# Output projection of a cross attention: from fp32 matmuls to three passes of 16-bit halves, placed behind the first scores of the next group

## Chip, cores and metric

One core of one Trainium2 chip runs the whole kernel. The metric is the device time of one execution in microseconds; the profile takes one execution apart. Engines are called TensorE (PE in the profile, its weight loads PEld), VectorE (DVE), ScalarE (ACT), GpSimd (POOL) and SyncE (SP, which here only issues DMAs).

## What is computed

A perceiver block over 4 batches: `x` is (4, 128, 128), the context (4, 2048, 128) with a mask of valid keys. Three residual steps follow each other; the change is in the first.

```python
x = x + xattn(ctx, layernorm(x), mask)      # 16 heads of 64; keys and values from context and latents
x = x + local_attn(layernorm(x))            # window of 32
x = x + moe_ffn(layernorm(x))               # 8 experts, 2 chosen
# end of xattn, per batch b:
out = einsum('bhln,bhnd->bhld', softmax(scores), v)   # 16 heads, 128 queries, 64 columns
out = out.transpose(0, 2, 1, 3).reshape(b, l, 1024)
return out @ Wout                           # Wout is (1024, 128)
```

## The kernel before

Matmuls whose operands need more than 16 bits are mostly made as three passes: an operand is kept as a high half (rounded to fp16) and a low half (what the rounding lost), and high x high, high x low and low x high are added up in PSUM (`three`, L504). The output projection of the cross attention is an exception: it multiplies fp32 operands.

**Stages.** Up to about 110 us weights are prepared, the context is normalised and turned, and the maxima of the scores are found. From 110 to about 227 us the cross attention runs. Then its tail, the local attention and the experts.

**The cross attention** loops over batches b (the first and the last written out, the two between them in a hardware loop) and over two groups g of 8 heads. A group goes over the context in chunks of 128 keys (n of them, known at run time, at least 2) with the latents as one chunk more. For a chunk TensorE computes scores (L506 to L508, two banks of 512 columns), ScalarE exponentiates (L958), GpSimd rounds the result to fp16 (L400), VectorE takes the low half (`split`, L1286), and TensorE adds the chunk's weighted keys to T1 or T2 (`values`, L684 to L686). Scores run one chunk ahead of values. The buffers of the probabilities are not doubled: the exponential waits for VectorE's split of the chunk before, GpSimd's rounding for TensorE's values of the chunk before.

**The end of a group** is finished while the next one starts. ScalarE rounds the sums T1 and T2 (`sums`, L963), VectorE takes their low half (L1292), TensorE multiplies them with the value weights (`head_values`, L642, 48 matmuls of 65 columns, into PSUM banks 6 and 7), VectorE divides by the softmax sums (`normalise`, L1269 and L1274), TensorE turns the result (`turn_heads`, L651, four fp32 transposes into bank 6), and ScalarE copies it to `oT` (`turned`, L990). After the second group of a batch all 1024 rows of `oT` are there, and `project` (L655 to L661) multiplies them with `wo_s` into bank 7: 8 fp32 matmuls, which the profile shows as 16. VectorE adds bank 7 to `xs` (`residual`, L1281).

**The order** is written out by hand for each engine in a function `batch` of its own; each engine runs its instructions in program order and waits for semaphores. On TensorE a group is: first scores, values of the latent chunk, `head_values` of the group before, the loop over chunks, the latent scores of the next group, `turn_heads`, the last values; in group 0 (from batch 1 on) `project(b - 1)` stands at the end. On VectorE a group is: `split(base + 1)`, `sums` for T2, `normalise`, the loop of splits, `split(base + n + 1)`, `sums` for T1; in group 0 `residual(b - 1)` stands at the end. ScalarE's `turned` stands behind the last exponentials of a group.

**Waits that matter here.** `head_values` waits for the remainder of the sums (`t_lo`), for `oT_copied` (bank 6 has been read) and for `x1_done` (bank 7 has been read):

```python
pe.wait_ge(s["t_lo"], 2 * q + 4)
pe.wait_ge(s["oT_copied"], q + 1)      # q = 2 * b + g
pe.wait_ge(s["x1_done"], b + 1)        # starts at 1, one more for each residual
```

GpSimd's `round_down(u)` (L394) waits, for each half, for the exponential and for the values matmul of chunk u - 1 (`pv_done`). `Wout` is loaded as the last of the first five transfers of SP (L243). GpSimd splits the experts' weights (`wide`, loaded at L261) into halves (L390, L392) before its first rounding; ScalarE waits for that (L993).

**The tail.** After batch 3, VectorE computes moments of the first three batches, `normalise(3, 1)`, the normalised rows of those batches (`rows`, L1109), and `residual(3)`. TensorE runs `head_values(3, 1)`, `turn_heads(3, 1)`, `turn_norm(0, 0)` (L734, which turns those rows) and `project(3)`.

Of the kernel before, what the change touches and what calls it, by code (L numbers as in the profile page):

```python
# [5 lines left out]
ALU = mybir.AluOpType  # L6
ACT = mybir.ActivationFunctionType
AX_X = mybir.AxisListType.X
F32 = mybir.dt.float32
# [11 lines left out]
def perceiver_block(nc, x, ctxt, mask, gains, Wq, Wkv, Wout,  # L21
# [24 lines left out]
    with ExitStack() as ctx:  # L46
# [3 lines left out]
        def sem(name):  # L50
# [61 lines left out]
        th = reg[:, 2048:3072].bitcast(F16).rearrange("p (t n) -> p t n", t=2)  # L112
        tl = reg[:, 3072:4096].bitcast(F16).rearrange("p (t n) -> p t n", t=2)
        on = reg[:, 4096:4608].rearrange("p (h d) -> p h d", h=HG)
        oT = reg[:, 4608:5632].rearrange("p (j n) -> p j n", j=NJ)
        rT = reg[0:64, 5632:5696].bitcast(F16)

        pick = reg[:, 6100:7124].bitcast(F16).rearrange("p (t k g m r d) -> p t k g m r d", t=2, k=2, g=4, m=4, r=4)
# [3 lines left out]
        rinv = sb("rinv", [128, HG], F32)  # L122
        wv = sb("wv", [128, 2, 2, H, DH + 1], F16)
        cw = sb("cw", [128, H, 2, 2], F16)
        wo_s = sb("wo_s", [128, NJ, D], F32)
        c32 = reg[:, 6100:6100 + B * 2 * H].rearrange("p (b t h) -> p b t h", b=B, t=2)
        mall = sb("mall", [128, H], F32)
        r32 = sb("r32", [128, 2, H], F32)
# [46 lines left out]


        names = """mb_turned a_trh xp_done k_clear k_block qk_split q_stacked k_stacked qk_fill va_done nb_done
            qk_32 mask_in x_in gb_in wk_in0 wk_in1 lat_scale wv_in wq_in wo_in late_in ctx_in0 ctx_in1
            const_done pool_fold fl_done cnt_done meta_done mb_done seq gt_done stat_ready rs_ready
            lat_ready fill hi lo c_done c_used ctx_rs z_ready zT_fill zT_copied slab_free q_scores q_max  # L180
            r_ready rT_done rT_copied row_set sc_ready exp_done p_ready pv_done t_hi t_lo u_done on_ready
# [52 lines left out]
        @block.sync  # L234
        def _(sp):
            sp.sem_inc(s["row_set"], 64)
            sp.dma_start(mk[:], mask_rows).then_inc(s["mask_in"], 16)
            for k in range(2):
                part = slice(k * INNER // 2, (k + 1) * INNER // 2)
                sp.dma_start(wkv_s[:, part], Wkv[:, part]).then_inc(s[f"wk_in{k}"], 16)  # L240
            sp.dma_start(wq_s, Wq).then_inc(s["wq_in"], 16)
            sp.dma_start(wkv_s[:, INNER:], Wkv[:, INNER:]).then_inc(s["wv_in"], 16)
            sp.dma_start(wo_s[:], Wout.rearrange("(j p) d -> p j d", p=128)).then_inc(s["wo_in"], 16)  # L243

            sp.wait_ge(s["meta_done"], 1)
            _, _, pairs, _ = counts(sp)
            with sp.Fori(0, B // 2) as pair:
                for par in range(2):
                    b = 2 * pair + par
                    n = pairs(b)  # L250

                    sp.wait_ge(s["slab_free"], b + 1)
                    sp.sem_inc(s["passed_sp"], 1)
                    with sp.Fori(0, n) as i:
                        sp.dma_start(raw_pairs[:, par, bass.ds(i, 1), :, :].rearrange("p o c d -> p (o c) d"),
                                     ctx_rows[bass.ds(b, 1), bass.ds(NP - 1 - i, 1), :, :, :]
                                     .rearrange("a o k c d -> (a o k) c d")).then_inc(s[f"ctx_in{par}"], 16)

            sp.wait_ge(s["slab_free"], B + 2)
            sp.wait_ge(s["c_done"], 1)  # L260
            sp.dma_start(wide, w12).then_inc(s["w_in"], 16)  # L261

            for b in range(B):
                sp.wait_ge(s["rT_copied"], b + 2)
                for k in range(4):
                    sp.dma_start(qq[127:128, k // 2, k % 2, b, :].rearrange("p (h l) -> p h l", h=H),
                                 rT[H * k:H * k + H, :]).then_inc(s["row_set"], 16)

            sp.wait_ge(s["c_done"], 1)
            sp.dma_start(rw_s, rw).then_inc(s["late_in"], 16)  # L270
            for k, w in enumerate((aWq, aWk, aWv, aWo)):
                sp.dma_start(aw[:, k, :], w).then_inc(s["late_in"], 16)
            for k, v in enumerate((abq, abk)):
                sp.dma_start(ab[:, k:k + 1], v.rearrange("(p o) -> p o", o=1)).then_inc(s["late_in"], 16)
            for k, v in enumerate((abv, abo)):
                sp.dma_start(abr[:, k, :], v.rearrange("(o d) -> o d", o=1).broadcast_to([128, 128])
                             ).then_inc(s["late_in"], 16)
            sp.wait_ge(s["ready_out"], 1)
            sp.dma_start(out_rows, xs[:]).then_inc(s["out_sent"], 16)
            sp.wait_ge(s["out_sent"], 16)  # L280
# [3 lines left out]
        def _(pool):  # L284
# [102 lines left out]
            for k, part in enumerate(WIDE):  # L387
                high, low = [p.rearrange("p t n -> p (t n)")[:, 704 * (k % 4):704 * (k % 4) + 704]
                             for p in (w1p if k < 4 else w2p)]
                pool.tensor_copy(high, wide[:, part]).then_inc(s["w_high"], 1)  # L390
                pool.wait_ge(s["w_high"], k + 1)
                pool.tensor_tensor(low, wide[:, part], high, ALU.subtract).then_inc(s["w_low"], 1)  # L392

            def round_down(u):  # L394
                for k in range(2):
# [55 lines left out]
        def _(pe):  # L451
# [203 lines left out]
            def project(b):  # L655

                pe.wait_ge(s["oT_copied"], 2 * b + 3)
                for j in range(NJ):
                    mm = pe.matmul(ps[:, UB + 1, 0:128], oT[:, j, :], wo_s[:, j, :],  # L659
                                   start=(j == 0), stop=(j == NJ - 1))  # L660
                mm.then_inc(s["xo_done"], 1)  # L661

            def scores(b, g, zT, t, u):
# [25 lines left out]
            def batch(b, first, last):  # L689
                n, off = number(b), before(b)  # L690
                for g in range(2):
                    base = 2 * (off + b) + g * (n + 1)
                    group_before = (b, 0) if g == 1 else (b - 1, 1)
                    scores(b, g, [at(zcT, 0, off), at(zcT, 1, off)], 0, base + 1)
                    if first and g == 0:
                        turn_shifts(B - 1)

                    pe.wait_ge(s["t_lo"], 2 * (2 * b + g) + 1)
                    values([at(zl, 0, b), at(zl, 1, b)], T2, base, True)
                    if g == 1 or not first:  # L700
                        head_values(*group_before)
                    if first and g == 0:

                        pe.wait_ge(s["rT_copied"], B + 1)
                    for k in range(2):

                        pe.matmul(ps[:, T1 + k, 0:2], zero2[:, 0:128], zero2[:, 128:130],
                                  start=True, stop=False, skip_group_check=True)
                    with pe.Fori(1, n) as i:
                        scores(b, g, [at(zcT, 0, off + i), at(zcT, 1, off + i)], 0, base + i + 1)  # L710
                        values([at(zc, 0, off + i - 1), at(zc, 1, off + i - 1)], T1, base + i, False)
                    if g == 0:
                        latent_scores(b, 1, base + n + 1)
                    elif not last:
                        latent_scores(b + 1, 0, base + n + 1)
                    if g == 1 or not first:
                        turn_heads(*group_before)
                    values([at(zc, 0, off + n - 1), at(zc, 1, off + n - 1)], T1, base + n, False)
                    if g == 0 and not first:
                        project(b - 1)  # L720


            pe.wait_ge(s["wo_in"], 16)
            latent_scores(0, 0, 0)
            batch(0, True, False)
            with pe.Fori(1, B - 1) as b:
# [169 lines left out]
        def _(act):  # L896
# [88 lines left out]
            def turned(b, g):  # L985

                act.wait_ge(s["oT_fill"], 2 * b + g + 2)

                act.wait_ge(s["xo_done"], b + 1)
                copy(oT[:, 4 * g:4 * g + 4, :].rearrange("p j n -> p (j n)"), ps[:, 6, :]  # L990
                     ).then_inc(s["oT_copied"], 1)

            act.wait_ge(s["w_low"], len(WIDE))  # L993
            exps(0, 0.0)
            batch(0, True, False)
            with act.Fori(1, B - 1) as b:
# [78 lines left out]
        def _(dve):  # L1075
# [202 lines left out]
            def residual(b):  # L1278
                dve.wait_ge(s["xo_done"], b + 2)
                row = xs[:, bass.ds(b, 1), :].rearrange("p o d -> p (o d)")  # L1280
                dve.tensor_tensor(row, ps[:, 7, 0:128], row, ALU.add).then_inc(s["x1_done"], 1)  # L1281

            def split(u):
                for k in range(2):
                    dve.wait_ge(s["p_hi"], 2 * u + k + 1)
# [11 lines left out]
            def batch(b, first, last):  # L1297
                n, off = number(b), before(b)
                for g in range(2):
                    base = 2 * (off + b) + g * (n + 1)  # L1300
                    split(base + 1)
                    sums(b, g, 1)
                    if g == 1 or not first:
                        normalise(*((b, 0) if g == 1 else (b - 1, 1)))
                    with dve.Fori(1, n) as i:
                        split(base + i + 1)
                    if g == 0 or not last:

                        split(base + n + 1)
                    sums(b, g, 0)  # L1310
                    if g == 0 and not first:
                        residual(b - 1)

            split(0)
            batch(0, True, False)
# [4 lines left out]
            dve.wait_ge(s["x1_done"], B)  # L1320
            moments(xs, GROUPS[0])
            normalise(B - 1, 1)
            rows(xs, 1, GROUPS[0]).then_inc(s["lat_ready"], 1)
            residual(B - 1)

# [165 lines left out]
```

## Time and profile before

| | us |
|---|---|
| median of 3 runs | 327.87 (327.36 to 328.13) |
| profiled execution, its time | 328.31 |
| its span, first to last instruction | 326.4 |
| TensorE busy | 268.5 (82%) |
| VectorE busy | 231.6 (71%) |
| ScalarE busy | 151.2 (46%) |
| GpSimd busy | 126.4 (39%) |

The mean granted clock of TensorE is 0.914 of full speed. Times in the rows below are microseconds from the span's start. A row of a timeline gives start, duration, engine, line, operation, operands and count; what stands in brackets is the idle time of that engine before the row and what ended it. Records of the same kind that follow each other are merged.

### The profile page before, as it was taken

The numbers are of one execution on the slowest core, as the hardware profiler recorded it, in microseconds if no ns is written. First come the engines' busy times: TensorE is split into PE (matmuls) and PEld (weight loads), VectorE is DVE, ScalarE is ACT, GpSimd is POOL, SyncE is SP. The second block draws the span as 40 slices with busy tenths as digits, with TensorE's granted clock in tenths as the row PEclk, the third lists the DMA queues.
The fourth block names the chain that finished last, engine by engine and source line by source line (L and its number), as shares of the span: only waits on it lengthen the run. The fifth ranks groups of instructions, "written<-read, shape, count | busy, mean of one in ns | idle before, by whom it ended". The sixth has DMA issues, their size and how long they took to land.

```text
span 326.4 us, 6717 instructions
## 1 busy us (share of the span) xinstructions
PE 268.5 (82%) x1985; PEld 144.0 (44%) x1985; DVE 231.6 (71%) x401; ACT 151.2 (46%) x271; POOL 126.4 (39%) x187
## 2 busy tenths in 40 slices
PE   1999677876778899999999999995695888569994
PEld 1645222643343335455446444643543555343553
DVE  7689789696969967566746656565359855658984
ACT  1377568102020164655455464556155876424541
POOL 7527787609600153434443545443400000011551
PEclk9999899599797999999999999998788967857999
DMA  6400010150000010000000000000000000000001
GB/s 175 149 2 17 16 34 0 34 235 2 2 2 0 2 35 20 3 2 0 0 0 0 0 2 0 2 0 0 1 3 0 2 0 2 0 0 4 0 2 32
DMA packets 6473, 6.37 MB, mean 20 GB/s; under 512 B 1456, under 2 KB 5808, under 8 KB 6320
## 3 DMA queue, kind: packets, MB, share of 16 engines
q1 hardware_dynamic: 5776, 5.78, 5.8%
q10 hardware_dynamic: 672, 0.26, 0.3%
q8 instruction: 14, 0.23, 0.3%
q14 instruction: 11, 0.09, 0.1%
HBM read 5.72 MB, written 0.26 MB: 18 GB/s over the span
## 4 chain that ended last, share of the span: by engine, by line
PE 43%; DVE 25%; issue 10%; POOL 8%; ACT 7%; DMA 2%; DVEq 1%; POOLq 1%; SPq 0%; ACTq 0%
PE ps L642 4%; PE ps L506 4%; DVE qq L1164 3%; DVE reg L1257 3%; POOL reg L400 3%; PE ps L507 3%; PE ps L508 3%; PE ps L588 3%; PE ps L684 3%; DVE reg L1286 3%; PE ps L659 3%; PE ps L591 3%; PE ps L686 2%; PE ps L685 2%; DVE reg L1292 2%
## 5 line engine op out<-in xcount | busy, mean ns | idle before, releaser
L400 POOL CAST reg<-reg 128x512 f16<-128x512 f32 x64 | 50.8, 794 | 83.1 <-PE ps L686 57.4
L1286 DVE TENSOR_TENSOR reg<-reg 128x512 f16<-128x512 f32 x64 | 44.0, 697 | 34.4 <-POOL reg L400 34.4
L906 ACT ACTIVATE qq<-ps 128x512 f16<-128x512 f32 (+5 forms) x50 | 33.4, 697 | 27.3 <-PE ps L734 9.0
L958 ACT ACTIVATE reg<-ps,reg 128x512 f32<-128x512 f32 x48 | 31.6, 687 | 23.0 <-DVE reg L1286 17.4
L906 ACT ACTIVATE reg<-ps 128x1024 f16<-128x1024 f32 (+2 forms) x24 | 18.1, 755 | 49.5 <-PE ps L557 34.9
L1257 DVE TENSOR_REDUCE reg<-ps 128x1024 f32 x24 | 28.6, 1222 | 2.6 <-PE ps L591 1.5
L588 PE MATMUL ps<-zcT,qq 128*128 x96 | 21.2, 307 | 9.2 <-DVE reg L1257 4.5
L431 POOL TENSOR_TENSOR rsl<-rsl,neghalf 128x3 f32<-128x3 f32 (+1 forms) x4 | 2.8, 706 | 60.0 <-DVE rsl L1103 60.0
L1292 DVE SCALAR_TENSOR_TENSOR reg<-ps,reg 128x1024 f16<-128x1024 f32 x16 | 19.5, 1221 | 8.3 <-ACT reg L963 8.3
L963 ACT ACTIVATE reg<-ps 128x1024 f16<-128x1024 f32 x16 | 16.4, 1025 | 17.7 <-PE ps L642 15.0
L591 PE MATMUL ps<-mkb,identb 128*128 128x512 bf16 x48 | 20.9, 435 | 0.0
L684 PE MATMUL ps<-reg,zc 128*128 128x512 f16 x48 | 18.3, 381 | 2.2 <-DVE reg L1286 2.0
L1027 ACT ACTIVATE qq<-ps,qq 128x128 f32<-128x128 f32 x64 | 18.5, 399 | 3.1 <-DVE qq L1353 3.1
L446 POOL TENSOR_TENSOR zc<-zc 128x512 f16<-128x512 f32 x10 | 11.6, 1159 | 19.7 <-ACT zc L906 19.7
L506 PE MATMUL ps<-qq,zcT 128*128 128x512 f16 (+1 forms) x48 | 18.2, 379 | 0.3 <-ACT reg L958 0.2
L588 PEld LDWEIGHTS ps<-zcT,qq 128*128 128x128 f16 x96 | 8.5, 107 | 22.4 <-DVE reg L1257 10.2
L1375 DVE TENSOR_TENSOR qq<-ps,qq 128x512 f16<-128x512 f32 x16 | 11.0, 690 | 10.3 <-ACT qq L906 10.3
L1164 DVE TENSOR_TENSOR qq<-ps,qq 128x1024 f16<-128x1024 f32 x16 | 18.3, 1217 | 0.0
L685 PE MATMUL ps<-reg,zc 128*128 128x512 f16 x48 | 18.2, 379 | 0.0
L686 PE MATMUL ps<-reg,zc 128*128 128x512 f16 x48 | 18.2, 379 | 0.0
L508 PE MATMUL ps<-qq,zcT 128*128 128x512 f16 (+1 forms) x48 | 18.2, 379 | 0.0
L507 PE MATMUL ps<-qq,zcT 128*128 128x512 f16 (+1 forms) x48 | 18.2, 379 | 0.0
(237 smaller groups left out, 633.3 us busy)
## 6 DMA issues: line engine op xcount, KB each, us to landing
reg<-in_L_ffn_w SPq DMA_DIRECT2D x1, 2112.0 KB, 9.3
raw<-in_ctx SPq DMA_DIRECT2D x6, 128.0 KB, 2.1
reg<-in_L_xattn_Wkv SPq DMA_DIRECT2D x2, 256.0 KB, 6.2
reg<-in_L_xattn_Wq SPq DMA_DIRECT2D x1, 512.0 KB, 7.2
reg<-in_L_xattn_Wkv SPq DMA_DIRECT2D x1, 512.0 KB, 8.1
wo_s<-in_L_xattn_Wout SPq DMA_DIRECT2D x1, 512.0 KB, 9.0
xs<-in_x ACTq DMA_DIRECT2D x1, 256.0 KB, 6.3
qq<-reg SPq DMA_DIRECT2D x16, 4.0 KB, 1.7
```

The source lines that it names most:

```text
L400: pool.tensor_copy(ph[:, k, :], p32[:, k, :]).then_inc(s["p_hi"], 1)
L506: pe.matmul(dst, ah, bh, start=True, stop=False)
L507: pe.matmul(dst, ah, bl, start=False, stop=False)
L508: return pe.matmul(dst, al, bh, start=False, stop=True)
L588: pe.matmul(bank[:, m * 256:m * 256 + 256], query(4 * k + 2 * j + m, 0), keys, start=m == 0, stop=False, skip_group_check=True)
L591: mm = pe.matmul(bank, identb[:, bass.ds(NP * b + NP - 1 - i, 1)].broadcast_to([128, 128]), mkb[:, None, :].broadcast_to([128, 2, 256]), s ...
L684: pe.matmul(d, z[0], ph[:, k, :], start=alone, stop=False, skip_group_check=True)
L906: return act.activation(o, i, ACT.Copy)
L958: act.activation(p32[:, k, :], ps[:, k, :], ACT.Exp, bias=bias, scale=XSCALE).then_inc(s["exp_done"], 1)
L1164: dve.tensor_tensor(o, i, high, ALU.subtract).then_inc(s["lo"], 1)
L1257: dve.tensor_reduce(mt[b % 2][:, bass.ds(i + 1, 1), 4 * k:4 * k + 4].rearrange("p o h -> p (o h)"), ps[:, w:w + 2, :].rearrange("p k (h n) ...
L1286: dve.tensor_tensor(pl[:, k, :], p32[:, k, :], ph[:, k, :], ALU.subtract).then_inc(s["p_ready"], 1)
```

## The change

`Wout` is loaded later, into a scratch region, and GpSimd splits it into two fp16 halves. ScalarE copies the turned heads as fp16, and VectorE takes their low half. The projection becomes 24 matmuls of fp16 operands. `project(b - 1)` moves from the end of group 0 of batch b to behind the first scores of group 1, and `residual(b - 1)` moves with it, on VectorE, from behind the last sums of group 0 to behind the first split of group 1.

```diff
-        oT = reg[:, 4608:5632].rearrange("p (j n) -> p j n", j=NJ)
+        oT = [reg[:, c:c + 512].bitcast(F16).rearrange("p (j n) -> p j n", j=NJ) for c in (4608, 5120)]
...
-        wo_s = sb("wo_s", [128, NJ, D], F32)
+        wo_s = reg[:, 4224:5248]
+        wo = sb("wo", [128, 2, NJ, D], F16)
...
-            sp.dma_start(wo_s[:], Wout.rearrange("(j p) d -> p j d", p=128)).then_inc(s["wo_in"], 16)
-
...
             sp.dma_start(wide, w12).then_inc(s["w_in"], 16)
 
+            sp.wait_ge(s["c_done"], 1)
+            sp.dma_start(wo_s.rearrange("p (j d) -> p j d", j=NJ), Wout.rearrange("(j p) d -> p j d", p=128)
+                         ).then_inc(s["wo_in"], 16)
...
+            pool.wait_ge(s["wo_in"], 16)
+            high, low = [wo[:, k, :, :].rearrange("p j d -> p (j d)") for k in range(2)]
+            pool.tensor_copy(high, wo_s).then_inc(s["wo_split"], 1)
+            pool.wait_ge(s["wo_split"], 1)
+            pool.tensor_tensor(low, wo_s, high, ALU.subtract).then_inc(s["wo_split"], 1)
+
...
                 for j in range(NJ):
-                    mm = pe.matmul(ps[:, UB + 1, 0:128], oT[:, j, :], wo_s[:, j, :],
-                                   start=(j == 0), stop=(j == NJ - 1))
+                    for k, (a, w) in enumerate(((0, 0), (0, 1), (1, 0))):
+                        mm = pe.matmul(ps[:, UB + 1, 0:128], oT[a][:, j, :], wo[:, w, j, :],
+                                       start=(j == 0 and k == 0), stop=(j == NJ - 1 and k == 2))
                 mm.then_inc(s["xo_done"], 1)
...
                     scores(b, g, [at(zcT, 0, off), at(zcT, 1, off)], 0, base + 1)
                     if first and g == 0:
                         turn_shifts(B - 1)
+                    if g == 1 and not first:
+                        project(b - 1)
 
...
-                    if g == 0 and not first:
-                        project(b - 1)
-
-
-            pe.wait_ge(s["wo_in"], 16)
+
+
+            pe.wait_ge(s["wo_split"], 2)
...
-                copy(oT[:, 4 * g:4 * g + 4, :].rearrange("p j n -> p (j n)"), ps[:, 6, :]
-                     ).then_inc(s["oT_copied"], 1)
+                copy(oT[0][:, 4 * g:4 * g + 4, :].rearrange("p j n -> p (j n)"), ps[:, 6, :]
+                     ).then_inc(s["oT_hi"], 1)
 
             act.wait_ge(s["w_low"], len(WIDE))
+            act.wait_ge(s["wo_split"], 2)
...
+            def turned_low(b, g):
+
+                dve.wait_ge(s["oT_hi"], 2 * b + g + 1)
+                heads = slice(4 * g, 4 * g + 4)
+                dve.tensor_tensor(oT[1][:, heads, :].rearrange("p j n -> p (j n)"), ps[:, 6, :],
+                                  oT[0][:, heads, :].rearrange("p j n -> p (j n)"), ALU.subtract
+                                  ).then_inc(s["oT_copied"], 1)
+
...
                     split(base + 1)
+                    if g == 1 and not first:
+                        residual(b - 1)
                     sums(b, g, 1)
                     if g == 1 or not first:
                         normalise(*((b, 0) if g == 1 else (b - 1, 1)))
                     with dve.Fori(1, n) as i:
                         split(base + i + 1)
+                    if g == 1 or not first:
+                        turned_low(*((b, 0) if g == 1 else (b - 1, 1)))
                     if g == 0 or not last:
 
                         split(base + n + 1)
                     sums(b, g, 0)
-                    if g == 0 and not first:
-                        residual(b - 1)
...
             normalise(B - 1, 1)
+            turned_low(B - 1, 1)
             rows(xs, 1, GROUPS[0]).then_inc(s["lat_ready"], 1)
             residual(B - 1)
```

## Rows read from the trace of the kernel before

**Rows 1.** The page: span, and TensorE's busy time and instructions.

```profile
span 326.4 us, 6717 instructions
...
PE 268.5 (82%) x1985; PEld 144.0 (44%) x1985; DVE 231.6 (71%) x401; ACT 151.2 (46%) x271; POOL 126.4 (39%) x187
```

**Rows 2.** Timeline around the first in-loop projection, batch 1.

```profile
142.17 0.38 PE L686 MATMUL ps<-reg,zc 128*128 128x512 f16 x1
...
142.70 2.05 PE L659 MATMUL ps<-wo_s,reg 128*128 128x128 f32 x16 [0.15 <-ACT reg L906]
...
144.59 0.38 PE L506 MATMUL ps<-qq,zcT 128*128 x1
...
145.66 0.28 DVE L1281 TENSOR_TENSOR xs<-ps,xs 128x128 f32 x1
...
146.86 1.81 POOL L400 CAST reg<-reg 128x512 f16<-128x512 f32 x2 [2.98 <-PE ps L686]
...
147.18 1.62 PE L642 MATMUL ps<-wv,reg 128*128 128x65 f16 x48
...
148.71 0.69 DVE L1286 TENSOR_TENSOR reg<-reg 128x512 f16<-128x512 f32 x1 [0.51 <-POOL reg L400]
```

**Rows 3.** Timeline at the second and third in-loop projections.

```profile
170.97 0.38 PE L686 MATMUL ps<-reg,zc 128*128 128x512 f16 x1
...
175.56 1.62 PE L642 MATMUL ps<-wv,reg 128*128 128x65 f16 x48
...
205.03 0.38 PE L686 MATMUL ps<-reg,zc 128*128 128x512 f16 x1
...
209.77 1.62 PE L642 MATMUL ps<-wv,reg 128*128 128x65 f16 x48
```

**Rows 4.** Timeline behind the head matmuls of the second site.

```profile
177.30 1.02 ACT L963 ACTIVATE reg<-ps 128x1024 f16<-128x1024 f32 x1 [2.03 <-PE ps L642]
...
181.30 0.10 PEld L684 LDWEIGHTS ps<-reg,zc 128*128 x1 [0.68 <-issue]
```

**Rows 5.** Timeline of the cross attention's tail.

```profile
227.25 0.76 DVE L1274 TENSOR_TENSOR reg<-ps,rinv 128x256 f32<-128x256 f32 x2
227.92 1.28 DVE L1109 TENSOR_SCALAR xn<-xs,mvl,rsl 128x128 f32<-128x128 f32 x3
...
229.21 0.60 ACT L906 ACTIVATE reg<-ps 128x512 f32<-128x512 f32 x1 [2.14 <-PE ps L651]
...
229.95 3.28 PE L659 MATMUL ps<-wo_s,reg 128*128 128x128 f32 x16
```

**Rows 6.** DMA issues, the issue of the wide transfer, GpSimd's timeline.

```profile
reg<-in_L_ffn_w SPq DMA_DIRECT2D x1, 2112.0 KB, 9.3
...
wo_s<-in_L_xattn_Wout SPq DMA_DIRECT2D x1, 512.0 KB, 9.0
...
L261 SPq DMA_DIRECT2D reg<-in_L_ffn_w x1: 366/366/366, 63.6 to 63.6; - x1
...
85.46 1.56 POOL L392 TENSOR_TENSOR reg<-reg 128x704 f16<-128x704 f32 x1
111.82 1.29 POOL L400 CAST reg<-reg 128x512 f16<-128x512 f32 x2 [24.80 <-ACT reg L958]
```

**Rows 7.** TensorE, last stage: second and last of twelve matmuls; weight loads.

```profile
302.10 0.22 PE L849 MATMUL ps<-reg,zc 128*128 128x128 f16 x1
...
302.66 0.22 PE L850 MATMUL ps<-reg,zc 128*128 128x128 f16 x1
...
L847 PEld LDWEIGHTS ps<-reg,zc 128*128 128x128 f16 x44 | 4.3, 97 | 3.1 <-issue 1.6 <-DVE zc L1452 1.1 <-POOL zc L446 0.4
```

**Rows 8.** Groups by line and shape: a VectorE subtraction from PSUM.

```profile
L1375 DVE TENSOR_TENSOR qq<-ps,qq 128x512 f16<-128x512 f32 x16 | 11.0, 690 | 10.3 <-ACT qq L906 10.3
```

**Rows 9.** Head matmuls of the tail; windows (length, PE busy, granted clock).

```profile
224.88 2.09 PE L642 MATMUL ps<-wv,reg 128*128 128x65 f16 x48 [2.38 <-DVE reg L1292]
...
226.00:232.50 6.50, 5.33 (x37) 0.50 0.00 1
```

More of the change, by code:

```diff
@@ L177, in perceiver_block @@
         names = """mb_turned a_trh xp_done k_clear k_block qk_split q_stacked k_stacked qk_fill va_done nb_done
-            qk_32 mask_in x_in gb_in wk_in0 wk_in1 lat_scale wv_in wq_in wo_in late_in ctx_in0 ctx_in1
+            qk_32 mask_in x_in gb_in wk_in0 wk_in1 lat_scale wv_in wq_in wo_in wo_split oT_hi late_in ctx_in0 ctx_in1
             const_done pool_fold fl_done cnt_done meta_done mb_done seq gt_done stat_ready rs_ready
```

## The prediction

> **What bounds the kernel now.** The page first [rows 1]: TensorE is busy for 82% of the span. That is an average over stages, so the stage in which the change lies was read next, in order of time. From 110 to 227 us it computes the cross attention, eight groups in a row. In the middle of it TensorE hardly pauses: the timeline around the first projection [rows 2] shows one work item behind the other, from the last value matmul of the group before (L686 at 142.17) over the projection (L659), six score matmuls (L506 at 144.59) and six value matmuls to the 48 head matmuls (L642 at 147.18). The other two in-loop projections lie in the same sequence [rows 3]. After the head matmuls the chain changes engine: ScalarE rounds the sums (L963), VectorE takes the remainder (L1292), divides (L1274) and splits the next probabilities (L1286); two of its rows are [rows 4]. It starts only when L642 has ended, so whatever delays L642 delays the stage. The fourth projection lies in the tail, where nothing covers it [rows 5].
>
> The profiled execution took 328.31 us, 326.4 of it the span; the median of the runs is 327.87, so 0.44 us comes off at the end. I call a difference of 0.2% (0.66 us) what a measurement can tell from none.
>
> **The change part by part.**
>
> *Loading and splitting Wout.* The transfer moves on SP's queue from the start to behind the wide one issued at 63.6 us, whose 2112 KB landed in 9.3 us; the 512 KB of Wout landed in 9.0 us [rows 6]. Even carried one after the other they are there by about 82 us. SP's next duty, the shift rows, waits for a later result than the wide transfer did; an issue more in front of it moves nothing. GpSimd then casts 128x1024 and subtracts. The subtraction of 704 columns (L392) took 1.56 us, so 2.27 for 1024, and the cast is no dearer: up to 4.5 us for both. GpSimd was free from 87.0 us and then idle 24.8 us before L400 [rows 6]. If that cover were gone it would cost those 4.5 us; I take nothing. Taking the early transfer away can gain at most the little by which it slows those issued before it; it is the last of them, so I take nothing.
>
> *The projection itself.* Now 16 fp32 passes, recorded as 2.05 us in the loop and 3.28 us in the tail [rows 2, 5]. After: 24 matmuls of 16-bit operands, 128 columns. Of twelve such matmuls in the last stage the second starts at 302.10 and the twelfth at 302.66 us, ten steps of 0.056 us [rows 7]: 24 x 0.056 = 1.35 us.
>
> A rule of the Trainium skill speaks against this. "TensorE: Matmul & The Clock Gate", section "Back-to-back issue gap", has a sustained spacing of about 81 ns at 128 columns in a stream of weight loads and matmuls. By it the three in-loop projections would be an estimated 1.8 us longer in all than at the row's pace. By that rule little of the gain is left; this trace has 56 ns, and the measurement decides.
>
> *The move, on TensorE.* From one matmul pace (0.22) behind L686 to the start of L642 is 4.79 us at the first site (142.39 to 147.18), 4.37 at the second (171.19 to 175.56), 4.52 at the third (205.25 to 209.77) [rows 2, 3]. Scores and values alone are 147.18 - 144.59 = 2.59 us. With the new projection between them they end 3.94 us after the same point. So TensorE arrives at the head matmuls earlier, by 0.85, 0.43 and 0.58 us. The projection does not wait: the scores in front of it give ScalarE and VectorE 1.3 us for the two halves of oT.
>
> *The move, on VectorE: a new wait.* The head matmuls of group 1 wait for x1_done to reach b + 1 (L635), since they overwrite the bank of the projection's result. That needs residual(b - 1). Before, it was done in the group before (L1281 at 145.66, well before 147.18 [rows 2]). After, it stands behind split(base + 1) on VectorE's in-order queue, whose second half needs GpSimd's second cast, which needs the value matmuls that TensorE issues just before the head matmuls. So TensorE, having finished the values, must sit out cast, cast, split and residual. The rows have this chain: values end about 147.18, the casts L400 run from 146.86 for 1.81 us, the second split starts at 148.71 and lasts 0.69, so ends at 149.40 [rows 2], 2.22 us after the values. Add the residual, 0.28 [rows 2], and two semaphore steps of 0.05 (the split starts 0.04 behind the casts): a stall of 2.60 us. The head matmuls start 3.94 + 2.60 = 6.54 us after the reference point instead of 4.79, 4.37 and 4.52. That is **1.75 + 2.17 + 2.02 = 5.94 us** later. Queued behind them are the next scores and values; ScalarE's L963 and all of [rows 4] wait for them. Downstream, the weights of the next L684 came 0.68 us late, waiting for the same chain [rows 4], so the shift is not absorbed. Bounds: 5.0 to 6.6 us.
>
> *VectorE's low half of oT*, 128x512 from PSUM. Its nearest row is L1375, 0.69 us [rows 8]. Six come before two splits. VectorE waits 0.51 us before a second split [rows 2], so at worst 0.18 us stays, and only where a group starts with no projection and VectorE's L1292 ends the wait (three boundaries): 0 to 0.54. I take 0.3. The seventh, in group 1 of the last batch, ends before L963 releases L1292.
>
> *The tail.* VectorE runs its program in order: normalise, the new low half, the three rows (L1109), and TensorE turns those rows (L734) before it projects. Before, L1109 started at 227.92 beside the transposes; now it waits for ScalarE's copy to end (229.21 + 0.60 = 229.81 [rows 5]), a step of 0.05 and 0.69 us of low half: 230.55. The shift is 2.6 us, less 0.1 since L1109 follows L1274 at 228.01: 2.5. All that hangs on it, L734 and the projection, moves by that. The projection itself was 3.28 us for 16 passes at the clock granted there, 0.50, which is 1.2 GHz [rows 9]; 24 matmuls at that level are 24 x 0.112 = 2.7: 0.6 back. Net **1.95 us**; with the projection at full clock 0.6, with nothing saved 2.6.
>
> *The clock.* Before the tail's head matmuls TensorE was idle 2.38 us; while they ran the granted clock fell to 0.50, and the 48 took 2.09 us, not 1.62 [rows 2, 9]. The new stalls are 2.6 us long, inside a stage that now keeps 1.00. A fall at a site costs from nothing to a doubled L642 (1.47 more). As the nearest row is neither always repeated nor excluded by anything, I take 0.4 us a site, **1.2 us**; ends 0 and 4.4.
>
> Sum: 5.94 + 0.3 + 1.95 + 1.2 = 9.4 us. 328.31 + 9.4 - 0.44 = **337.2 us**.
>
> **The rivals.**
>
> *No wait (B).* If the residual were reached before TensorE gets to the head matmuls, what stays is the gain of 1.86 us on TensorE against 0.3 and 1.95: 0.4 us more, 328.3 us, no difference that could be told. For it: before, the residual had 1.2 us to spare. Against it: the order of waits above has a value matmul in it that TensorE issues after the projection.
>
> *Faster (C).* Same place, the three boundaries, with the tail's projection at full clock: -1.86 + 0.3 + 0.6 = -0.9 us, 327.0 us. It decides if the stall stays under 0.08 us a site and the clock rises before the projection. For it: the clock was back at full level just after the projection of before. Against it: the longer pause in front now.
>
> *Weight loads set the pace (D).* Each 16-bit matmul here has its own weight load of 97 ns [rows 7]. If these didn't overlap, a projection would be 2.33 us, 0.98 more, three times 2.9: 340.1 us. The rows speak against it, since the same loads stand beside matmuls 56 ns apart.
>
> *The split is late (E)*, with its cover gone, so that the stage starts 4.5 us late: 341.7. Against it, over 20 us of cover.
>
> **How the numbers follow.** Forecast (A) 0.87, B 0.04, C 0.04, D 0.03, E 0.02. A's own range: low ends 5.0 + 0 + 0.6 + 0 = 5.6 us more, 333.5; high, 6.6 + 0.54 + 2.6 + 4.4 = 14.1, which asks for every bad end at once; 341.0 is where I stop, and D lies inside. Range 333.0 to 341.0, with about 0.8 of the chance. Faster by over 0.2%: 0.04 (C). Within 0.2%: 0.04 (B). Slower: 0.92.
>
> **What would show each step.** Right: TensorE idle some 2.6 us before L642 of group 1 in batches 1 to 3, released by VectorE's residual, and no such gap in group 0; the in-loop projection at about 1.35 us; the tail's L1109 rows 2.5 us behind normalise; GpSimd's two Wout instructions near 87 us with a long idle behind them. Wrong: those head matmuls starting right behind the values (then B or C), a projection of over 2 us (D), a first score matmul later than 110 us (E), or a granted clock of 0.50 for several us after each stall, which would put the time at the upper end.

## The result

The changed kernel takes 340.36 us (median of 4 runs) against 327.62 us: 1.0387 of the time before, 95% interval 1.0314 to 1.0459. A second series gave 1.0363 (1.0315 to 1.0411), 11.9 us. It was forecast slower, at 337.2 us within 333.0 to 341.0. The ratios here and below leave out runs more than 1.5% above the fastest of their kernel (six of twelve in the late load and split together, at most five in any other series), the medians do not.

The profiled execution took 340.34 us. The page after, against [rows 1]:

```profile
span 338.2 us, 6791 instructions
...
PE 272.5 (81%) x2017; PEld 145.7 (43%) x2017; DVE 237.9 (70%) x409; ACT 151.0 (45%) x271; POOL 125.5 (37%) x189
```

The span is 11.8 us longer. TensorE is busy for 4.0 us of them and idle for the other 7.8. The list of who waited for whom has a first line that was not there before (releaser, total, times, longest):

```profile
PE ps L650 <- DVE xs L1291: 7.0, 3, 2.4
```

L650 are the head matmuls (L642 before), L1291 the residual (L1281 before). The timeline of the changed kernel at the first site, to be held against [rows 2]:

```profile
144.95 0.38 PE L695 MATMUL ps<-reg,zc 128*128 128x512 f16 x1
145.17 0.38 PE L514 MATMUL ps<-qq,zcT 128*128 x1
...
146.47 1.50 PE L668 MATMUL ps<-wo,reg 128*128 128x128 f16 x24
...
147.81 0.38 PE L693 MATMUL ps<-reg,zl 128*128 128x512 f16 x1
...
148.79 1.81 POOL L408 CAST reg<-reg 128x512 f16<-128x512 f32 x2 [2.67 <-PE ps L695]
148.88 0.38 PE L695 MATMUL ps<-reg,zl 128*128 128x512 f16 x1
149.43 0.69 DVE L1304 TENSOR_TENSOR reg<-reg 128x512 f16<-128x512 f32 x1 [0.94 <-POOL reg L408]
150.63 0.69 DVE L1304 TENSOR_TENSOR reg<-reg 128x512 f16<-128x512 f32 x1 [0.51 <-POOL reg L408]
151.24 0.28 DVE L1291 TENSOR_TENSOR xs<-ps,xs 128x128 f32 x1
151.58 1.62 PE L650 MATMUL ps<-wv,reg 128*128 128x65 f16 x48 [2.32 <-DVE xs L1291]
```

Scores start behind the last values, the projection takes 146.47 to 147.81 = 1.34 us, the values follow. Then TensorE stands until the two casts, their splits and the residual have run. It starts the heads 6.41 us after it could start the scores (145.17 to 151.58). The second and third site have 6.41 and 6.50 us (175.56 to 181.97, 211.51 to 218.01).

The trace divides the 11.8 us of span as follows. From the start of the latents' scores to the tail's head matmuls: 112.94 to 234.75 = 121.81 us, before 110.10 to 224.88 = 114.78, so 7.03 more. Of these the three sites are 19.32 - 13.68 = 5.64, and the last group, behind the third site, is 1.6 longer. The tail, from its head matmuls to its residual, has 10.20 against 8.38: 1.82 more. What lies ahead of the cross attention is 2.84 longer, what lies behind its tail 0.1.

Ahead of the cross attention it is the granted clock that differs. The constants are TensorE's short matmuls with `cw`; from them to the first scores of the cross attention the windows of the two kernels (length, TensorE busy, granted clock, DMA share, GB/s) are, before and after:

```profile
58.05:110.10 52.05, 39.62 (x295) 0.87 0.12 43
```

```profile
57.84:112.94 55.10, 43.69 (x295) 0.75 0.15 50
```

The same 295 records keep TensorE busy for 4.1 us more.

The last group is longer because the granted clock fell behind the third pause. Windows of the changed kernel around it, and the head matmuls there:

```profile
217.00:218.00 1.00, 0.00 (x0) 1.00 0.00 0
218.00:219.00 1.00, 0.99 (x27) 0.80 0.00 0
219.00:222.00 3.00, 3.00 (x32) 0.50 0.02 5
```

```profile
218.01 2.35 PE L650 MATMUL ps<-wv,reg 128*128 128x65 f16 x48 [2.41 <-DVE xs L1291]
```

The level is 0.50, 1.2 GHz, and L650 needs 2.35 us instead of 1.62. Before, no window between 110 and 225 us was below full clock. The tail of the changed kernel, against [rows 5]:

```profile
237.34 0.76 DVE L1284 TENSOR_TENSOR reg<-ps,rinv 128x256 f32<-128x256 f32 x2 [0.24 <-DVE rinv L1279]
...
239.30 0.60 ACT L915 ACTIVATE reg<-ps 128x512 f16<-128x512 f32 x1 [2.37 <-PE ps L659]
239.93 0.69 DVE L1297 TENSOR_TENSOR reg<-ps,reg 128x512 f16<-128x512 f32 x1 [1.84 <-ACT reg L915]
240.54 0.85 DVE L1119 TENSOR_SCALAR xn<-xs,mvl,rsl 128x128 f32<-128x128 f32 x3
241.45 0.90 PE L743 MATMUL ps<-ident,xn 128*128 128x128 f32 x3 [2.18 <-DVE xn L1119]
242.14 2.77 PE L668 MATMUL ps<-wo,reg 128*128 128x128 f16 x24
```

VectorE waits 1.84 us for ScalarE's copy before it takes the low half, and the rows, which need neither, wait behind it; TensorE idles 2.18 us for them. The projection takes 2.77 us at half clock.

### The profile page after: what moved, and what is told of

Same layout as the page of the kernel before. It is cut to its first block, busy times and chain, and to the rows that moved or that the text cites. A ratio compares the mean times of both kernels' runs of the same rounds, so it can differ in the third digit from the quotient of the medians.

```text
span 338.2 us, 6791 instructions
## 1 busy us (share of the span) xinstructions
PE 272.5 (81%) x2017; PEld 145.7 (43%) x2017; DVE 237.9 (70%) x409; ACT 151.0 (45%) x271; POOL 125.5 (37%) x189
## 4 chain that ended last, share of the span: by engine, by line
PE 40%; DVE 27%; issue 12%; POOL 8%; ACT 6%; DMA 2%; DVEq 1%; POOLq 1%; SPq 0%; ACTq 0%
PE ps L650 4%; DVE reg L1304 4%; POOL reg L408 4%; DVE qq L1174 3%; PE ps L514 3%; PE ps L596 3%; DVE reg L1267 3%; PE ps L599 3%; PE ps L516 3%; PE ps L515 3%; PE ps L693 3%; PE ps L695 2%; PE ps L694 2%; PE ps L668 2%; DVE reg L1310 2%
## 5 line engine op out<-in xcount | busy, mean ns | idle before, releaser
L408 POOL CAST reg<-reg 128x512 f16<-128x512 f32 x64 | 46.9, 733 | 95.4 <-PE ps L695 68.3
L1304 DVE TENSOR_TENSOR reg<-reg 128x512 f16<-128x512 f32 x64 | 44.9, 720 | 21.5 <-POOL reg L408 21.4
L915 ACT ACTIVATE qq<-ps 128x512 f16<-128x512 f32 (+5 forms) x50 | 33.2, 693 | 29.1 <-PE ps L743 10.7
L915 ACT ACTIVATE reg<-ps 128x1024 f16<-128x1024 f32 (+2 forms) x24 | 18.1, 754 | 52.1 <-PE ps L565 37.4
L596 PE MATMUL ps<-zcT,qq 128*128 x96 | 23.6, 338 | 8.3 <-DVE reg L1267 4.1
L599 PE MATMUL ps<-mkb,identb 128*128 128x512 bf16 x48 | 23.4, 487 | 0.0
L650 PE MATMUL ps<-wv,reg 128*128 128x65 f16 x384 | 14.2, 200 | 10.7 <-DVE xs L1291 7.0
L693 PE MATMUL ps<-reg,zc 128*128 128x512 f16 x48 | 18.3, 381 | 2.3 <-DVE reg L1304 2.3
L650 PEld LDWEIGHTS ps<-wv,reg 128*128 128x128 f16 x384 | 13.2, 101 | 14.6 <-DVE xs L1291 5.6
L596 PEld LDWEIGHTS ps<-zcT,qq 128*128 128x128 f16 x96 | 9.5, 116 | 22.9 <-DVE reg L1267 9.9
L514 PE MATMUL ps<-qq,zcT 128*128 128x512 f16 (+1 forms) x48 | 18.7, 389 | 0.4 <-ACT reg L967 0.3
L515 PE MATMUL ps<-qq,zcT 128*128 128x512 f16 (+1 forms) x48 | 18.5, 385 | 0.0
L516 PE MATMUL ps<-qq,zcT 128*128 128x512 f16 (+1 forms) x48 | 18.4, 384 | 0.0
```

Source lines behind the costliest of these rows:

```text
L408: pool.tensor_copy(ph[:, k, :], p32[:, k, :]).then_inc(s["p_hi"], 1)
L514: pe.matmul(dst, ah, bh, start=True, stop=False)
L515: pe.matmul(dst, ah, bl, start=False, stop=False)
L516: return pe.matmul(dst, al, bh, start=False, stop=True)
L596: pe.matmul(bank[:, m * 256:m * 256 + 256], query(4 * k + 2 * j + m, 0), keys, start=m == 0, stop=False, skip_group_check=True)
L599: mm = pe.matmul(bank, identb[:, bass.ds(NP * b + NP - 1 - i, 1)].broadcast_to([128, 128]), mkb[:, None, :].broadcast_to([128, 2, 256]), s ...
```

## Experiments

Runs of one kernel spread widely here (the kernel before from 324.95 to 332.67 us in one series), so ratios carry their intervals. Single terms are read in the traces: "stage" is from the latents' scores to the tail's head matmuls, 114.78 us before. Theory: the head matmuls wait for the residual, which stands behind splits that wait for TensorE itself. Rivals: the 16-bit passes and low halves; the granted clock; the late load and split.

**Residual first.**

```diff
-                    split(base + 1)
                     if g == 1 and not first:
                         residual(b - 1)
+                    split(base + 1)
```

> The changed kernel with residual(b - 1) ahead of split(base + 1) on VectorE in group 1; nothing else differs. Theory (the head matmuls wait for casts, splits and the residual): the pause of 2.3 to 2.4 us before L650 at the three sites goes, L650 follows the values at once, 6.4 us from the last L695 become some 3.95, so 3 x 2.45 = 7.4 us less: about 333.0 us. Rival (the loss lies in the low halves of oT on VectorE and in the longer tail): no more than the 0.28 us of the residual moves, 340 us. Rival (what counts is the falls of TensorE's clock in the maxima stage and at the stalls): 337 to 340 us, by chance.

Measured: 329.61 us median (10 runs), 1.0071 (1.0027 to 1.0115); 10.7 us below the 340.36 that the changed kernel had in its own series. Its first site:

```profile
147.15 1.50 PE L668 MATMUL ps<-wo,reg 128*128 128x128 f16 x24
...
149.09 0.28 DVE L1291 TENSOR_TENSOR xs<-ps,xs 128x128 f32 x1
...
149.78 1.62 PE L650 MATMUL ps<-wv,reg 128*128 128x65 f16 x48
```

The residual is done 0.4 us before TensorE wants it, and no idle time stands at L650. The stage is 112.57 us: 9.24 less than in the changed kernel, of which the three sites give 2.48, 2.49 and 2.62, and the last group, with no fall of the clock, 1.63. This order alone decides the sign of the stage: 2.2 us below before instead of 7.0 above. The total came out 3.4 us below what I expected of it. In the trace the stage gives back 1.9 us more than the 7.35 of the three pauses, most of it the fall of the clock, with which I had not reckoned; the rest lies within the spread of the runs.

**Rows first in the tail too** (`rows` ahead of `turned_low(B - 1, 1)`, added to the above).

> As e1, and in the tail the normalised rows are made before the low half of oT. Theory: rows start at once behind the division again, the low half follows ScalarE's copy and ends beside TensorE's three transposes; the projection starts some 0.5 us later than in the kernel before and is 0.5 us shorter, so of the 1.8 us that the tail grew nearly all comes back: about 331.2 us if the start of the cross attention stays 2.8 us later than before, about 328 us or below if that was chance. Rival (the tail is longer for the copy to 16 bits or for the clock): the same as e1.

Measured: 329.1 us (12 runs), 1.005 (1.0006 to 1.0093); stage 112.58, tail 9.34. The head matmuls of its tail ran at half clock (2.74 us), so the tail is better compared from the end of the division to the residual: 5.36 us (226.32 to 231.68), in the changed kernel 6.85 (238.10 to 244.95), before 5.25 (228.01 to 233.26). The order costs 1.5 us of the 1.6 lost there. In the medians it shows as 0.5 us only, which is inside the intervals.

**The high half's passes first** (added to the above): the projection waits for the low half of oT before its last 8 matmuls only.

```diff
-                pe.wait_ge(s["oT_copied"], 2 * b + 3)
-                for j in range(NJ):
-                    for k, (a, w) in enumerate(((0, 0), (0, 1), (1, 0))):
+                pe.wait_ge(s["oT_hi"], 2 * b + 2)
+                for k, (a, w) in enumerate(((0, 0), (0, 1), (1, 0))):
+                    if a == 1:
+                        pe.wait_ge(s["oT_copied"], 2 * b + 3)
+                    for j in range(NJ):
```

> As e2, and the projection runs its 16 matmuls with the high half of oT first and waits for the low half only before the last 8. Theory (in the tail what is left is the wait for the low half): the projection starts with the end of the transposes of the rows, 0.4 to 0.5 us earlier than in e2, tail 8.9 us instead of 9.3; the cross attention stays at 112.6 us. Total 0.4 us below e2. Rival: nothing, since the half clock sets the tail; the same as e2.

Measured: 328.23 us (12 runs), 1.0005 (0.9969 to 1.0041), the best of the 16-bit kernels and no better than before. From the division to the residual 3.15 us (229.69 to 232.84), but the clock had risen to 1.00 by 230.00 us, ahead of the projection, so I can't divide the gain between order and clock.

**Back to the old place.** `project` and `residual` stand at the end of group 0 again; passes, low halves and tail as changed.

> The changed kernel with project(b - 1) and residual(b - 1) back at the end of group 0; the 16-bit passes, the low halves and the tail as in the changed kernel. Theory: no pause, the in-loop projections are 0.5 us shorter than the fp32 ones, the tail 1.8 us longer: 1.8 - 1.5 + 0.3 = 0.6 us over the kernel before, 328.3 us, plus whatever part of the late start is not chance (up to 2.8). Rival (the 16-bit passes or low halves cost what was lost): 335 to 340 us.

Measured: 332.41 us (4 runs), 1.017 (1.0101 to 1.024). The expectation missed: the stage is 115.03 us, 0.25 longer than before, not shorter. The row shows why:

```profile
145.96 1.51 PE L668 MATMUL ps<-wo,reg 128*128 128x128 f16 x24 [0.88 <-DVE reg L1297]
```

At the old place TensorE waits 0.88 us for the low half, more than the shorter projection saves. Behind the first scores that wait is covered. The stage explains little of the 4.6 us by which the runs are longer than before: of the 4.1 us in the trace's span 2.6 lie ahead of the cross attention and 0.9 in the tail. So the move and the halves belong together, and the move is right if the residual is where TensorE needs it.

**The residual moved alone**, in the kernel before.

```diff
                     split(base + 1)
+                    if g == 1 and not first:
+                        residual(b - 1)
                     sums(b, g, 1)
...
-                    if g == 0 and not first:
-                        residual(b - 1)
```

> The kernel before with residual(b - 1) alone moved on VectorE behind split(base + 1) of group 1; the fp32 projection stays at the end of group 0. Theory: the wait alone, without the gain on TensorE: head matmuls 2.45 us behind the end of the values at three sites, 7.4 us more, about 335.2 us. Rival (the pause needs the projection between scores and values): within 1 us of the kernel before.

Measured: 338.87 us (4 runs), 1.0364 (1.0289 to 1.0439), nearly as slow as the changed kernel, with no other part of it, and 3.7 us above what I expected. The timeline:

```profile
149.00 0.69 DVE L1286 TENSOR_TENSOR reg<-reg 128x512 f16<-128x512 f32 x1 [0.51 <-POOL reg L400]
149.61 0.28 DVE L1281 TENSOR_TENSOR xs<-ps,xs 128x128 f32 x1
```

```profile
149.95 2.51 PE L642 MATMUL ps<-wv,reg 128*128 128x65 f16 x48 [2.32 <-DVE xs L1281]
```

The three sites are 2.48, 2.44 and 2.57 us longer (7.49; 7.4 was expected), and here the clock fell at the first: that part of the stage is 1.59 us longer. Together they are the stage's 123.84 us against 114.78, and 9.1 of the 10.1 us by which the span is longer.

**The fp32 projection moved**, residual first, no halves.

> The kernel before with the fp32 projection moved behind the first scores of group 1 and the residual ahead of split(base + 1): the move without the 16-bit halves, with an unchanged tail and load. Theory: scores 1.3, projection 1.9, values 1.3 give 4.5 us a site against 4.79, 4.37 and 4.52 before: the same time as the kernel before within 0.5 us. If moving the projection alone were what shortens a site, it would be 1 to 2 us faster.

Measured: 327.58 us (12 runs), 0.9989 (0.9942 to 1.0037); stage 114.16. As expected: the move by itself is worth 0.6 us in the trace and nothing that the runs can tell. Its tail, whose code is that of before, took 6.75 us instead of 8.38: the clock stayed at 1.00 there, so this is what the half clock costs a tail.

**Late load only**, in the kernel before.

> The kernel before with the load of Wout moved behind the wide transfer, nothing else. Four traces with the late load and the split start the cross attention at 109.8 to 113.6 us, two without it at 110.1 and 110.4, and the medians of those four are 2 to 3 us above what their stages account for. Theory L (the late load or what it shifts costs in the maxima stage): 2 to 3 us over the kernel before. Theory K (the granted clock falls there by chance, as often in either kernel, and six traces are too few): within 0.5 us of the kernel before, with the start of the cross attention spread over 109 to 114 us in both.

Measured: 328.38 us (12 runs), 1.0009 (0.9969 to 1.0049). No cost can be told.

**GpSimd busy 3.4 us longer**, in the kernel before: it redoes 1024 columns of the experts' split.

> The kernel before with 1024 columns more to cast and subtract on GpSimd ahead of its wide split (they redo a part of it), so that GpSimd is busy until 90 us as in the changed kernel; nothing waits for it. Theory S (the late split slows VectorE's two-input steps or shifts the granted clock in the maxima stage: from the constants to the first scores of the cross attention three of four traces with the late split have 54.5 to 55.8 us, five without it 52.1 to 52.7): 2 to 3 us over the kernel before. Theory K (chance): within 0.5 us of the kernel before, and 52 us for that stage.

Measured: 328.91 us (12 runs), 1.002 (0.9982 to 1.0057). No cost can be told, and its trace has 52.8 us from the constants to the first scores, near the 52 of the theory of chance. The added work stood ahead of the wide split here, not behind it.

**Late load and late split together**, in the kernel before; the two halves are written and never read.

> The kernel before with Wout loaded late and split by GpSimd behind the wide split, as in the changed kernel, but the halves are never read: the fp32 projection, its place and the tail are those of the kernel before. Five of six traces with 16-bit halves split late have 54.5 to 55.8 us from the constants to the first scores of the cross attention, six others 52.1 to 52.8. Theory S2 (late load and late split together shift the maxima stage): 54.5 us or more there and 2 to 3 us over the kernel before. Theory K (neither): 52 to 53 us there, within 0.7 us of the kernel before.

Measured: 330.76 us (12 runs), 1.0051 (1.0002 to 1.01), 1.7 us, with the interval's end at zero; but 53.1 us from the constants to the first scores in its trace, which is not the 54.5 that the theory wanted. The expectation missed in one half. The trace decides less than it seems to, as it is of the second fastest of the twelve runs (326.81 us).

**Early load and early split**, on top of residual and rows first.

> e2 (residual first, rows before the low half in the tail) with Wout loaded where the kernel before loads it, into the end of the tile zc, which is unused then, and split by GpSimd at about 16 us, where it waits for the first context. Stages: cross attention 2.2 us shorter than before, tail the same within 0.2. Theory L (late load and split cost 2 to 3 us ahead of the cross attention): 325.5 us, 2 us faster than the kernel before and 2 to 3 us below e2. Theory K (chance): as e2, and both 2 us below before once there are enough runs. Rival: the split on GpSimd delays the first context's statistics, which stand on the chain at 21 us: up to 3 us more.

Measured: 329.54 us (12 runs), 1.0022 (0.9976 to 1.0068), as the version with the late load. The rival on GpSimd hit, though not by the statistics that it named: GpSimd's two instructions, and VectorE beside them:

```profile
15.56 1.10 POOL L337 CAST wo<-zc 128x1024 f16<-128x1024 f32 x1
16.75 2.13 POOL L339 TENSOR_TENSOR wo<-zc,wo 128x1024 f16<-128x1024 f32 x1
```

```profile
15.17 3.79 DVE L1200 TENSOR_SCALAR xn<-xs,mvl,rsl 128x127 f32<-128x127 f32 x4
18.99 0.43 DVE L1203 CAST zl<-xn 128x512 f16<-128x512 f32 x1
```

The same four rows of VectorE take 1.10 us in the kernel before (L1191 at 14.98); here they last 3.79 us and end with GpSimd's subtraction (18.88): the third row ends at 16.74, the cast at 16.66, and the fourth takes 2.29 us and ends at 18.96. The constants of this kernel start at 60.8 us, in the two other kernels of the same series at 59.0 and 59.5. From there to the first scores it has 52.5 us, fewer than most kernels with a late split, so the trace looks as if what was taken out at 85 us came back at 17 us. It is one trace; the medians alone show no difference of the two places. The Trainium skill, "SBUF — State Buffer", section "Who interferes with whom", says that a `tensor_scalar` of VectorE can enter a mode in which it and a GpSimd instruction contend for one pair of ports, and that the second to issue waits for the whole of the first. The trace agrees as to the wait: 2.7 us more, and each of the last two rows ends 0.08 us behind the GpSimd instruction beside it. Which of the two issued first it doesn't decide (16.67 for the fourth row, 16.75 for the subtraction).

**The changed kernel again.**

> The changed kernel once more, for a second trace and more runs, since runs of one kernel spread over 7 us here. Theory: pauses of 2.3 to 2.4 us at the three sites again; one or two falls of the granted clock to 0.50 at them, at other sites than before, each 1.6 us; the tail 10.2 us. Theory S: the maxima stage 54 us or more again; theory K: about as often 52.

Measured: 339.94 us (6 runs), 1.0363 (1.0315 to 1.0411). Pauses of 2.32, 2.33 and 2.41 us; the clock fell at the second and third:

```profile
183.00:186.00 3.00, 3.00 (x45) 0.53 0.00 0
...
220.00:223.00 3.00, 3.00 (x51) 0.50 0.02 5
```

From the second pause to the next head matmuls it took 1.59 us longer than in the first trace of this kernel, where the clock stayed up there; from the third to the tail's head matmuls 1.52 us longer than before. The tail is 10.62 us. From the constants to the first scores it has 54.7 us at a granted clock of 0.78.

**The kernel before again.**

> The kernel before once more, for a second trace of it: the same time within its spread (325 to 331 us); from the constants to the first scores 52.1 us as in the first trace if that stage is steady, 54 us or more if it varies by itself.

Measured: 327.61 us (8 runs), 0.9984 (0.9947 to 1.0022). Its stage is 114.76 us, as in the first trace (114.78), but constants to first scores are 53.6 us, not 52.1: that part varies by itself. The cross attention starts at 112.55 us, only 0.4 ahead of the changed kernel's first trace, though this is the longest of the eight runs (330.22 us).

## Why the prediction came out as it did

*The wait, right.* It was put at 2.60 us a site and 5.94 us in all, with TensorE's earlier arrival taken off. Measured 5.64 in all. Counted as the prediction does, from one matmul pace behind the start of the last L695 (149.10), the first wait is 2.48 us; the 2.32 in brackets count from the recorded end of that matmul. The second split ends at 151.32, 2.22 us after that point, as forecast; what was too much are the steps around the residual, which starts 0.08 us ahead of the split's recorded end instead of 0.05 behind it. Moving the residual alone gives the wait, putting it first takes it away: this cause is shown from both sides. That nothing downstream would absorb it was right too: between the sites the stretches are those of before within 0.15 us.

*The projection, right.* 1.34 us for 24 matmuls, 1.35 forecast from [rows 7]: start-to-start is 56 ns. The 81 ns that the Trainium skill states ("TensorE: Matmul & The Clock Gate", section "Back-to-back issue gap"), an estimated 1.94 us a projection, don't hold here. Rivals B, C and D fall.

*The low half of oT, a small miss to the other side.* I took 0.3 us; the three stretches from one group's head matmuls to the next that have it and neither pause nor fall of the clock are 0.03 to 0.13 us shorter than before. A possible reason, not tested alone: while VectorE takes it, GpSimd's two casts run in 1.26 us, where two of them beside a split took 1.81 us ([rows 2] has such a pair):

```profile
144.86 1.26 POOL L408 CAST reg<-reg 128x512 f16<-128x512 f32 x2 [1.77 <-PE ps L695]
...
145.47 0.69 DVE L1297 TENSOR_TENSOR reg<-ps,reg 128x512 f16<-128x512 f32 x1 [1.23 <-ACT reg L915]
```

*The tail, right.* 1.95 forecast, 1.82 and 2.2 in two traces, and by the mechanism named: rows behind the low half, and the projection at half clock 0.51 us shorter (2.77 against 3.28).

*The clock, right in kind, short in size.* 1.2 us were taken. In three traces with nine pauses it fell four times, at each of the three sites at least once and by no rule that I can see, at 1.52 to 1.63 us a fall: 2.1 us a run. Nobody can read from one trace at which pause it will fall; that it costs 1.6 us where it does can now be read from rows.

*Load and split, put at nothing: the term that the forecast lacks, and its cause is open.* GpSimd's cover was there, as the changed kernel's timeline of GpSimd shows:

```profile
86.31 2.16 POOL L400 TENSOR_TENSOR wo<-reg,wo 128x1024 f16<-128x1024 f32 x1
114.75 1.21 POOL L408 CAST reg<-reg 128x512 f16<-128x512 f32 x2 [26.27 <-ACT reg L967]
```

So rival E falls as it was put. Still the cross attention started 2.84 us later, at 112.94 us instead of 110.10, and the prediction has no term for that. In the runs, late load and late split together cost 1.7 us (0.1 to 3.3); for the late load alone and for the longer work on GpSimd the figures are 0.3 (-1.0 to 1.6) and 0.7 (-0.6 to 1.9), which overlap with it, so it is not shown that it takes both. The kernel with residual and rows first points to a loss of that kind too: its stage and tail are together 1.2 us shorter than before, its runs 1.6 us longer (0.2 to 3.0).

Where the time goes can be read, though not why. Six traces have 16-bit halves split late. In five of them the stretch from the constants to the first scores takes 54.5 to 55.8 us at a granted clock of 0.75 to 0.79; the sixth has 51.7 us at 0.90. The other eight traces, two of the kernel before and the one that isolates load and split among them, have 52.1 to 53.6 us at 0.84 to 0.90. What lowers the clock in the five is not shown: in the sixth and in the experiment that isolates load and split the same two GpSimd instructions run at about 86 to 90 us too.

For the first trace the terms are 5.64 for the sites, 1.63 for the fall of the clock, 0.24 less in the other stretches, 1.82 for the tail, 2.84 ahead of the stage and 0.1 behind it: 11.8 us of span. The runs have 12.7 us in the first series and 11.9 in the second.

The point was 3.2 us low. The range held since its upper end had room for a fall of the clock at every pause; the median lies 0.6 us under that end. That it also held the 2.84 us for which there was no term is luck.

## What to carry over

When a step moves within an engine's hand-written order, list every wait that its result releases, not only those that it has itself, and place it ahead of anything that needs the waiting engine's next instruction. Here one residual of 0.28 us, put behind a split instead of in front of it, made a loss of 7 us out of a gain of 2 in its stage. A new op in a tail goes behind what doesn't need it. And work moved to where an engine is idle is free only if no other engine is held up by it, as VectorE was at 17 us.

## What the runs showed that was not expected

A pause of TensorE of 2.3 to 2.4 us in an otherwise full stage costs up to 1.6 us more than itself, since the granted clock fell to 0.50 after four of nine such pauses. The stretch ahead of the cross attention, 295 records of TensorE either way, took 3.05 us more at a granted clock of 0.75 than at 0.87. A GpSimd cast and subtraction of 1024 columns made four VectorE rows take 3.79 us that take 1.10 alone. And the same kernel, unchanged, ran from 325 to 333 us, with an estimated 43 to 77 us at half clock in its runs (worked out from each run's span and mean clock, with 0.50 as the only level below full): with 12 runs against 23 the intervals here are still 0.4 to 0.5% to either side, where the prediction had called 0.2% enough.
